# Graph convolution and routed attention, one core: the output tiles of heads 5 and 6 regrouped around the last attention

## The chip, the cores and the metric

The kernel runs on one core of a Trainium2 chip. The metric is the device time of one execution in microseconds; the median of several executions counts. TensorE (PE in the rows), VectorE (DVE), ScalarE (ACT), GpSimd (POOL) and SyncE (SP) each work through a queue of their own in order, and wait for one another on semaphores. SP and POOL issue the DMAs.

## What is computed

```python
x = x + gcn(layernorm(x), edges, W, b)          # 1250 nodes, width 1024
# then, for each of 8 heads (64 wide), with 8 experts per head:
gates = sigmoid(x @ w_gate);  e = argmax(gates)         # one expert per node and head
values = gate * (x @ value_experts[e, h])               # 1024 -> 64
out = causal_softmax(q k^T / 8) @ values                # 1250 x 1250
y   = gate * (out @ output_experts[e, h])               # 64 -> 1024
x  += sum of y over the heads
```

All of it is f32. A product is made from parts (high times high, high times low, low times high) of operands split in two.

## The kernel before, in words

**A head's work** has four stages. *Values* (`values_tile`, L1404): dense products with `ring_hi` and `ring_lo` (L649 to L651), ten tiles of 48 matmuls of 256 columns. *Queries and keys* (`qk_step`, L1517): eight steps of 9 matmuls. *Attention* (`sim_row` L1427, `attend_step` L1194): ten rows i of 128 nodes, widths 256 to 1280. For a row PE makes scores, DVE the maximum (L1983), ACT the exponential (L1031), DVE the scaling (L1996 to L2002); for a pair of rows PE turns the probabilities (L1228), ACT copies their high part (`pT_hi`, L1040), DVE their low part (`pT_lo`, L2008), and PE multiplies by the values (L1220, L1221). *Output* (`y_tile`, L1480): the attention rows are sorted by expert into 17 tiles of 128, and each tile is multiplied by one expert's matrix: four matmuls of 512 columns (L1499, L1500) into two banks, evicted by ACT (first half, L1131) and DVE (second half, L2076) into one of a cycle of y buffers, and added to the rows of `out` in DRAM by an indirect DMA that POOL issues (`scatter_y`, L858, L868).

**The sorting** of a head goes through DRAM: PE folds the rows (`turn_rows`, L1451, L1460), ACT copies them out (`rows_part`, L1102, L1110), POOL scatters them, one indirect DMA for each of 10 blocks (`scatter_row`, L842, L844), SP reads them back sorted in one DMA of 1.1 MB (`load_sorted`, L709, L714), and POOL copies the node numbers out (`take_ids`, L852, L855). PE then turns four sorted tiles at a time (`s_group`, L1470, L1477), which ACT and DVE split (`s_hi_part` L1115, `s_lo_part` L2063).

**The order of the work is written out by hand**, for each engine. For g = 1 to 6 PE runs `values_and_attention(g)` (attention of head g between the steps of the values of head g + 1, L1535), then `output(g - 1)`, with the query and key steps of head g + 1 between its tiles (L1571 to L1586). So the output of head 5 stands beside the queries and keys of head 7. After that comes the last attention (L1588 on; `last_attention` of ACT, L1067, and of DVE, L2030), with all 17 tiles of head 6 between its steps, in rows 3 to 7 (`units_of`, L622); then the sorting of head 7, and its output alone.

**The chunks** of the output experts are loaded by SP into four raw buffers (`load_chunks`, L488) and split by ACT and DVE (`split_hi`, `split_lo`, L534, L548). Before, those of head 6 and 7 go into `last_hi`, `last_lo`, which lie over the inputs of the dense products and so wait until these are done; the last four chunks of head 7 are loaded behind `load_sorted(7)` and split after it.

**Waits that matter.** `y_free` (L615) makes an eviction wait until the scatter that used its y buffer before has landed. `scatter_y` for tile 0 of a head first waits until all scatters of the head before have landed (`sums_sent`, L610), since both add to the same rows. `exps` of row 1 (L1024) waits for the y buffers that overlie `prob`. In the output of head 6 both banks of a y tile are one slot: the four matmuls wait until ACT and DVE have both evicted the tile before. On POOL the ten row scatters of head 6 stand between the y scatters of head 5.

Of the kernel before, what the change touches and what calls it, by code (L numbers as in the profile page):

```python
# [89 lines left out]
LAST_SLOTS = 2 * EXPERTS  # L90
HALF_EXPERTS = EXPERTS // 2
Y_SET, Y_LAST = 6, 10


def is_last(h):

    return h >= HEADS - 2

# [6 lines left out]
def slots_of(stage, h):  # L105

    if stage == "G":
        return [0]
    if stage == "QK":
        return [12, 13]  # L110
    if stage == "O":
        if is_last(h):
            return [16 + EXPERTS * (h - HEADS + 2) + e for e in range(EXPERTS)]
# [3 lines left out]
    return LOW + MID  # L117

# [39 lines left out]
def y_cycle(h):  # L158

    return Y_LAST if is_last(h) else Y_SET  # L160
# [14 lines left out]
def build(nc, x, src, dst, gnn_w, gnn_b, w_q, w_k, w_gate, value_experts, output_experts, out):  # L175
    with ExitStack() as ctx:
# [14 lines left out]
        class Region:  # L191
# [121 lines left out]
        y_set = y_prob + y_own + [at("y_picked", shared_at, [P, D], F32)]  # L313
        y_last = ([at(f"y_lo{i}", ring_lo_at + 4 * D * i, [P, D], F32) for i in range(6)]
                  + [at(f"y_hi{i}", ring_hi_at + 4 * D * i, [P, D], F32) for i in range(4)])
        assert len(y_set) == Y_SET and len(y_last) == Y_LAST
# [6 lines left out]
        r = Region(0)  # L323
        last_hi = r.put("last_hi", [P, LAST_SLOTS, HALF], F32R)
        last_lo = r.put("last_lo", [P, LAST_SLOTS, HALF], F32R)
        last_s_hi = r.put("last_s_hi", [P, 2, JOBS, P], F32R)
        last_s_lo = r.put("last_s_lo", [P, 2, JOBS, P], F32R)
        rows_at = [sorted_at, ring_hi_at + 8 * 4 * HALF, r.next]
        o_rows = [at(f"o_rows{i}", offset, [P, TILES, OROW], F32) for i, offset in enumerate(rows_at)]
        assert r.next + 4 * TILES * OROW <= 8 * KT * NP and 4 * TILES * OROW <= 4 * 4 * HALF  # L330
# [198 lines left out]
        def output_place(h, e):  # L529

            slot = slots_of("O", h)[e]
            return [w[:, slot % 16, :] for w in ((last_hi, last_lo) if slot >= 16 else (ring_hi, ring_lo))]
# [52 lines left out]

        def y_bank(h, j):

            return 0 if h == HEADS - 2 else 2 * ((j + 1) % 2)

        def y_tile_of(h, j):  # L590

            return (y_last if is_last(h) else y_set)[j % y_cycle(h)]

        def s_tiles(h):

            return (last_s_hi, last_s_lo) if is_last(h) else (s_hi, s_lo)
# [18 lines left out]
        def y_free(eng, h, j):  # L615

            b = j % y_cycle(h)
            wait(eng, y_out[b], 16 * y_before(h, j, b))
            if not is_last(h) and j == 5:
# [14 lines left out]
        def chunks_in_output(h):  # L634

            if h + 3 < HEADS:
                return {1 + i: ("V", h + 3, i, i + 1) for i in range(4)}
            return {13 + i: ("O", HEADS - 2, i, i + 1) for i in range(4)}
# [22 lines left out]
        def _(sp):  # L661
# [47 lines left out]
            def load_sorted(h):  # L709

                rows_sent(sp, h)
                wait(sp, s_pe, WORDS * h)
                wait(sp, tok_done, h)
                sp.dma_start(o_sorted[:, :, :], o_dram[h].rearrange("(p j) c -> p j c", j=CAP)).then_inc(sorted_in, 16)  # L714
# [32 lines left out]
        def _(pool):  # L747
# [63 lines left out]
            def routing_consts():  # L811
# [9 lines left out]
                for i in range(JOBS):  # L821
                    pool.memset(digit[:, i:i + 1], float(16 ** i)).then_inc(route_made, 1)
# [29 lines left out]
            def take_ids(h):  # L852

                pool.wait_ge(sorted_in, 16 * (h + 1))
                pool.tensor_copy(tok[:, h % 2, :].unsqueeze(2), o_sorted[:, :, 2 * DH:OROW].bitcast(I32)).then_inc(tok_done, 1)  # L855
# [1287 lines left out]
```

## Time and profile before

| | us |
|---|---|
| median of 3 runs | 1476.03 |
| lowest and highest | 1469.61, 1477.78 |
| the profiled execution | 1472.44 |
| its span in the trace | 1470.7 |

| engine | busy us | share of the span |
|---|---|---|
| PE | 1283.2 | 87% |
| PE weight loads | 1106.2 | 75% |
| DVE | 984.5 | 67% |
| ACT | 628.6 | 43% |
| POOL | 439.6 | 30% |

A row of a timeline gives its start, its length, the engine, the line, the operation with out<-in, and in brackets the idle time before it with what ended it. Times in a trace count from the start of the span. The trace places the output of head 5 with the queries and keys of head 7 at 1264 to 1304 us, the last attention at 1313 to 1410, and the output of head 7 at 1429 to the end.

### The profile page before, as it was taken

The page shows a single profiled execution, that of the slowest core. Times are in us where ns is not written, and L with a number is a line of the kernel's source. Part 1 is how long each engine was busy: PE and PEld are TensorE (multiplying, and loading weights), DVE is VectorE, ACT ScalarE, POOL GpSimd, SP SyncE. Part 2 cuts the span into 40 slices and gives each one's busy share as a digit, 9 for nine tenths or more (in the row PEclk, how much of TensorE's full clock was granted, in tenths as well). Part 3 has the DMA queues.
Part 4 walks back from the last instruction along what each step waited for, and adds up shares of the span by engine and source line. Part 5 has one row for each costly group of instructions (what it writes and reads, how often), then busy time and mean ns, then how long its engine had stood idle before and what let it go on. Part 6 is the DMA issues. An engine that isn't in the chain of part 4 may idle for free.

```text
span 1470.7 us, 24094 instructions
## 1 busy us (share of the span) xinstructions
PE 1283.2 (87%) x8179; PEld 1106.2 (75%) x8180; DVE 984.5 (67%) x1926; ACT 628.6 (43%) x1171; POOL 439.6 (30%) x528
## 2 busy tenths in 40 slices
PE   5678897998899999999999999999999999956744
PEld 4446575787699998987997998898899799834632
DVE  7676887877456665775875676686587667555633
ACT  4667686312311233444434444444443434344432
POOL 4355574000000002006205403601620640363336
PEclk9899999999999999999999999999999999976767
DMA  7000101131704002219417514721831851375428
GB/s 238 1 1 17 42 2 44 72 115 66 262 2 119 15 1 73 85 27 164 121 30 130 144 40 92 140 81 37 150 119 30 143 133 37 69 162 95 68 77 140
DMA packets 127279, 124.43 MB, mean 85 GB/s; under 512 B 99479, under 2 KB 99479, under 8 KB 125111
## 3 DMA queue, kind: packets, MB, share of 16 engines
q0 software_dynamic: 22144, 46.32, 17.9%
q1 hardware_dynamic: 105015, 76.56, 17.8%
q8 instruction: 70, 1.15, 0.3%
q14 instruction: 50, 0.41, 0.1%
HBM read 62.43 MB, written 90.69 MB: 104 GB/s over the span
## 4 chain that ended last, share of the span: by engine, by line
PE 61%; DVE 12%; issue 4%; DMA 2%; ACT 2%; POOL 1%; POOLq 0%; SPq 0%; DVEq 0%; ACTq 0%
PE bank L649 12%; PE bank L651 12%; PE bank L650 12%; PE bank L1346 5%; PE bank L1499 4%; PE bank L1500 4%; DVE rowstat L1983 2%; PE bank L1220 2%; PE bank L1443 2%; PE bank L1444 2%; DVE pT_lo L2008 2%; PE bank L1221 1%; PE bank L1228 1%; DVE picked L1956 1%; PE bank L1460 1%
## 5 line engine op out<-in xcount | busy, mean ns | idle before, releaser
L649 PE MATMUL bank<-ring_hi,xT_hi 128*128 128x256 f32 (+1 forms) x1440 | 452.4, 314 | 6.1 <-DVE y_own L2076 4.0
L651 PE MATMUL bank<-ring_hi,xT_lo 128*128 128x256 f32 (+1 forms) x1440 | 429.2, 298 | 0.0
L650 PE MATMUL bank<-ring_lo,xT_hi 128*128 128x256 f32 (+1 forms) x1440 | 428.5, 298 | 0.0
L649 PEld LDWEIGHTS bank<-ring_hi,xT_hi 128*128 128x128 f32 x1440 | 279.0, 194 | 17.9 <-issue 9.0
L651 PEld LDWEIGHTS bank<-ring_hi,xT_lo 128*128 128x128 f32 x1440 | 277.9, 193 | 7.4
L650 PEld LDWEIGHTS bank<-ring_lo,xT_hi 128*128 128x128 f32 x1440 | 279.0, 194 | 3.5
L868 POOL DMA_INDIRECT out_dram<-y_prob,tok x36 | 56.2, 1562 | 382.7 <-ACT y_prob L1131 372.4
L1040 ACT ACTIVATE pT_hi<-bank 128x512 fp32r<-128x512 f32 x120 | 71.6, 598 | 192.7 <-PE bank L1228 192.7
L1031 ACT ACTIVATE prob<-bank,rowstat 128x256 f32<-128x256 f32 (+4 forms) x80 | 72.1, 901 | 141.8 <-DVE rowstat L1987 138.1
L1983 DVE TENSOR_REDUCE rowstat<-bank 128x1 f32<-128x256 f32 (+4 forms) x80 | 76.3, 954 | 74.1 <-PE bank L1447 73.2
L2008 DVE TENSOR_TENSOR pT_lo<-bank,pT_hi 128x512 fp32r<-128x512 f32 x120 | 80.4, 686 | 40.9 <-ACT pT_hi L1040 40.4
L1707 DVE TENSOR_SCALAR onehot<-iota,now,key_offset 128x320 bf16<-128x320 f16 x320 | 98.5, 371 | 8.1 <-issue 5.7
L868 POOL DMA_INDIRECT out_dram<-y_own,tok x54 | 85.7, 1587 | 26.9 <-issue 13.7
L1220 PE MATMUL bank<-pT_hi,vv 128*128 128x256 f32 x240 | 70.2, 312 | 23.2 <-DVE pT_lo L2008 22.7
L844 POOL DMA_INDIRECT o_dram<-o_rows,row_at x80 | 81.5, 1019 | 24.5 <-issue 20.4
L801 POOL TENSOR_SCALAR dyn<-iota,pool_src 128x128 bf16<-128x128 f16 x92 | 59.4, 656 | 89.3 <-PE bank L1287 87.5
L1265 PE MATMUL bank<-onehot 128*128 128x320 bf16 x320 | 63.2, 309 | 25.4 <-DVE onehot L1707 12.0
L561 DVE TENSOR_TENSOR ring_lo<-raw,ring_hi 128x512 fp32r<-128x512 f32 x89 | 58.7, 689 | 37.5 <-ACT ring_hi L546 37.5
L649 PE MATMUL bank<-xT_hi,ring_hi 128*128 128x512 f32 (+3 forms) x216 | 78.7, 364 | 4.6 <-DVE ring_lo L561 4.0
L546 ACT ACTIVATE ring_hi<-raw 128x512 fp32r<-128x512 f32 x97 | 57.4, 626 | 55.7 <-DMA raw<-L_ffn_value_experts_dram 54.6
L1228 PE MATMUL bank<-ident,prob 128*128 128x128 f32 x480 | 75.5, 283 | 3.1 <-DVE prob L2002 3.1
L650 PE MATMUL bank<-xT_lo,ring_hi 128*128 128x512 f32 (+3 forms) x216 | 77.4, 358 | 0.0
(237 smaller groups left out, 2648.4 us busy)
## 6 DMA issues: line engine op xcount, KB each, us to landing
raw<-L_ffn_value_experts_dram SPq DMA_DIRECT2D x128, 128.0 KB
raw<-_ffn_output_experts_dram SPq DMA_DIRECT2D x128, 128.0 KB
o_dram<-o_sorted SPq DMA_DIRECT2D x8, 1096.5 KB, 7.2
o_sorted<-o_dram SPq DMA_DIRECT2D x8, 1096.5 KB, 5.3
h<-in_x_dram SPq DMA_DIRECT2D x9, 512.0 KB, 5.7
xres<-in_x_dram SPq DMA_DIRECT2D x9, 512.0 KB, 3.3
out_dram<-xres SPq DMA_DIRECT2D x9, 512.0 KB, 2.6
raw<-in_L_gnn_W_dram SPq DMA_DIRECT2D x16, 256.0 KB
```

Source lines behind the costliest of these rows:

```text
L649: return [pe.matmul(acc_ap, w_hi, m_hi_ap, start=start, stop=False), pe.matmul(acc_ap, w_hi, m_lo_ap, start=False, stop=False), pe.matmul( ...
L650: pe.matmul(acc_ap, w_hi, m_lo_ap, start=False, stop=False),
L651: pe.matmul(acc_ap, w_lo, m_hi_ap, start=False, stop=stop)]
L844: pool.indirect_dma_start(o_dram[h][:, :], bass.IndirectOffsetOnAxis(ap=row_at[:, t, h:h + 1], axis=0), rows_of(h)[:, t, :], None).then_in ...
L868: pool.indirect_dma_start(out[:, :], bass.IndirectOffsetOnAxis(ap=tok[:, h % 2, j:j + 1], axis=0), y_tile_of(h, j)[:, :], None, bounds_che ...
L1031: act.activation(prob[:, i % 2, 0:w], bank[:, 2:5, :].rearrange("p b c -> p (b c)")[:, 0:w], ACT.Exp, bias=rowstat[:, 0, i % 2:i % 2 + 1], ...
L1220: pe.matmul(o, vv[:, u, :], pT_hi[:, nj % 2, cols(jj, 2 * P)], start=u == 0, stop=False)
L1228: last = pe.transpose(bank[:, 5 + n % 2, (2 * jj + i) * P:(2 * jj + i + 1) * P], prob[:, i, cols(2 * k + jj)], ident[:, :])
L1346: last = pe.matmul(bank[:, 2 * (t % 2) + n, :], a[:, t % 2, u, :], of[:, u, cols(n, HALF)], start=(begin and u == 0), stop=(end and u == T ...
L1707: return dve.tensor_scalar(to, iota[:, :], of, key_offset[:, b:b + 1], ALU.subtract, ALU.is_equal)
L1983: dve.tensor_reduce(rowstat[:, 2, i % 2:i % 2 + 1], bank[:, 2:5, :].rearrange("p b c -> p (b c)")[:, 0:w], AX_X, ALU.max).then_inc(max_don ...
L2008: dve.tensor_tensor(pT_lo[:, n % 2, :], bank[:, 5 + n % 2, :], pT_hi[:, n % 2, :], ALU.subtract).then_inc(pT_lo_done, 1)
```

## The change

Heads count from 0. The loop over g ends at 5. Then PE runs `values_and_attention(6)`, the eight query and key steps of head 7 with nothing between them, the folding of head 6's rows, and the last attention. Between the last attention's steps stand all 17 tiles of head 5 (rows 1 to 6) and tiles 0 to 7 of head 6 (rows 7 to 10, two each). Tiles 8 to 16 of head 6 follow the folding of head 7's rows, so they stand beside the sorting; then the output of head 7. All tiles beside the attention use banks 0 and 1, and now each pair of matmuls waits for its own bank only.

POOL scatters all ten row blocks of head 6 before any y tile of head 5, the first 8 row blocks of head 7 before y tile 6 of head 6, and the last 2 before y tile 8. From head 5 on the y cycle has 7 buffers (`Y_LAST`), none of which overlies `prob`; before, it was 6 for head 5 and 10 for heads 6 and 7. Head 6's first four chunks go into ring slots, and the chunks of both heads are split at other rows; head 7's last four are loaded before `load_sorted(7)` and split beside tiles 8 to 11 of head 6. Head 7's sorted rows have a buffer of their own (`sorted_last`). The word that holds four tile places has 6 bits for each instead of 4, and the places of heads 6 and 7 are shifted like those of the others (a few small DVE operations more, at the start of the heads).

```diff
-Y_SET, Y_LAST = 6, 10
+Y_SET, Y_LAST = 6, 7
+BESIDE = 8
+        def is_beside(h, j):
+            return h == HEADS - 3 or h == HEADS - 2 and j < BESIDE
         def y_bank(h, j):
-            return 0 if h == HEADS - 2 else 2 * ((j + 1) % 2)
+            if is_beside(h, j):
+                return 0
+            return 2 * (j % 2 if h == HEADS - 1 else (j + 1) % 2)
...
-        def units_of(i):
-            return {3: range(0, 3), 4: range(3, 7), 5: range(7, 11), 6: range(11, 15), 7: range(15, 17)}.get(i, [])
+        first, second = HEADS - 3, HEADS - 2
+        units = {1: [(first, j) for j in range(0, 3)], 2: [(first, j) for j in range(3, 6)],
+                 3: [(first, j) for j in range(6, 9)], 4: [(first, j) for j in range(9, 12)],
+                 5: [(first, j) for j in range(12, 15)], 6: [(first, j) for j in range(15, CAP)],
+                 **{7 + i: [(second, 2 * i), (second, 2 * i + 1)] for i in range(4)}}
+        groups_after = {1: (first, 1), 2: (first, 2), 3: (first, 3), 4: (first, 4), 6: (second, 0), 7: (second, 1)}
+        chunks_at_last = {1: ("O", second, 4, 6), 2: ("O", second, 6, 8),
+                          **{4 + i: ("O", second + 1, i, i + 1) for i in range(4)}}
```

SP, the order of the loads:

```diff
-            load_chunks(sp, "O", HEADS - 2, 0, 4)
+            load_chunks(sp, "O", HEADS - 2)
+            load_chunks(sp, "O", HEADS - 1, 0, 4)
             load_sorted(HEADS - 2)
-            load_chunks(sp, "O", HEADS - 2, 4)
-            load_chunks(sp, "O", HEADS - 1, 0, 4)
+            load_chunks(sp, "O", HEADS - 1, 4)
             load_sorted(HEADS - 1)
-            load_chunks(sp, "O", HEADS - 1, 4)
```

POOL, the order of the scatters:

```diff
             take_ids(HEADS - 3)
-            rows = None
+            scatter_rows(HEADS - 2)
             for j in range(CAP):
                 scatter_y(HEADS - 3, j)
-                if j == 4:
-                    rows = iter(rows_ready(HEADS - 2))
-                if rows:
-                    for t in itertools.islice(rows, 2):
-                        scatter_row(HEADS - 2, t)
             take_ids(HEADS - 2)
             for j in range(CAP):
+                if j == BESIDE - 2:
+                    scatter_rows(HEADS - 1, 0)
+                if j == BESIDE:
+                    scatter_rows(HEADS - 1, 1)
                 scatter_y(HEADS - 2, j)
-            scatter_rows(HEADS - 1, 0)
-            scatter_rows(HEADS - 1, 1)
             take_ids(HEADS - 1)
```

ACT:

```diff
-                if i == 1 and g >= 2:
+                if i == 1 and 2 <= g < HEADS - 1:
                     sums_sent(act, g - 2, (0, 1))
...
+            attention(HEADS - 2, chunks_in_attention(HEADS - 2))
+            split_hi(act, "O", HEADS - 2, 0, 4)
+            for i in range(3):
+                qk_hi_part(HEADS - 1, i)
+            s_hi_part(HEADS - 3, 0)
+            rows_part(HEADS - 2, 0)
+            last_attention(HEADS - 1)
             rows_part(HEADS - 1, 1, 8, TILES)
-            split_hi(act, "O", HEADS - 1, 4)
+            s_hi_part(HEADS - 2, BESIDE // JOBS)
+            output(HEADS - 2, {BESIDE + i: ("O", HEADS - 1, 4 + i, 5 + i) for i in range(4)}, BESIDE)
             s_hi_part(HEADS - 1, 0)
-            output(HEADS - 1, {})
+            output(HEADS - 1)
```

PE, in `y_tile`:

```diff
-                if g == HEADS - 2:
-                    pe.wait_ge(y_act, n)
-                    pe.wait_ge(y_dve, n)
-                elif j >= 2:
+                if g == HEADS - 3 and j == 0:
+                    pe.wait_ge(rows_done, HEADS - 1)
+                if g == HEADS - 2 and j == BESIDE - 2:
+                    pe.wait_ge(rows_done, HEADS)
+                if g == HEADS - 2 and j == BESIDE:
+                    pe.wait_ge(exp_done, 10 * HEADS)
+                if g == HEADS - 2 and j == BESIDE + 1:
+                    pe.wait_ge(rows_done, HEADS + 1)
+                if not is_beside(g, j) and (j >= 2 or g == HEADS - 1):
                     pe.wait_ge(y_act, n - 1)
                     pe.wait_ge(y_dve, n - 1)
                 for i in range(2):
+                    if is_beside(g, j):
+                        pe.wait_ge((y_act, y_dve)[i], n)
```

PE, the order of the work:

```diff
-            for g in range(1, HEADS - 1):
+            for g in range(1, HEADS - 2):
...
+            values_and_attention(HEADS - 2)
+            for k in range(KT):
+                qk_step(HEADS - 1, k)
+            pe.wait_ge(picked_done, 10 * HEADS)
+            turn_rows(HEADS - 2, 0)
+            at_of = {(HEADS - 3, 0): places(HEADS - 3, 0)}
+            pe.wait_ge(exp_done, 10 * (HEADS - 1))
+            s_group(HEADS - 3, 0)
             sim_row(HEADS - 1, 0)
...
                 if i == TILES - 1:
-                    pe.wait_ge(y_act, CAP * (HEADS - 1))
+                    pe.wait_ge(y_act, CAP * (HEADS - 2) + BESIDE - 2)
                     pe.wait_ge(o_done, 5 * HEADS - 1)
                     turn_rows_part(HEADS - 1, 0, 0, 8)
-            pe.wait_ge(y_dve, CAP * (HEADS - 1))
+            pe.wait_ge(y_dve, CAP * (HEADS - 2) + BESIDE)
             pe.wait_ge(o_done, 5 * HEADS)
             turn_rows_part(HEADS - 1, 1, 8, TILES)
-            first = places(HEADS - 1, 0)
             pe.wait_ge(exp_done, 10 * HEADS)
+            second_at = places(HEADS - 2, BESIDE // JOBS)
+            s_group(HEADS - 2, BESIDE // JOBS)
+            output(HEADS - 2, second_at, begin=BESIDE)
+            third_at = places(HEADS - 1, 0)
             s_group(HEADS - 1, 0)
-            output(HEADS - 1, first, {1: lambda: pe.wait_ge(rows_done, HEADS + 1)})
+            output(HEADS - 1, third_at)
```

DVE, the order of the work:

```diff
+            attention(HEADS - 2, chunks_in_attention(HEADS - 2))
+            pick(HEADS - 1, TILES - 1)
+            finish_values(HEADS - 1)
+            split_lo(dve, "O", HEADS - 2, 0, 4)
+            for i in range(3):
+                qk_lo_part(HEADS - 1, i)
+            s_lo_part(HEADS - 3, 0)
+            last_attention(HEADS - 1)
+            s_lo_part(HEADS - 2, BESIDE // JOBS)
+            output(HEADS - 2, {BESIDE + i: ("O", HEADS - 1, 4 + i, 5 + i) for i in range(4)}, BESIDE)
             s_lo_part(HEADS - 1, 0)
```

## Rows read from the trace of the kernel before

**Rows 1.** Windows: length; PE, PEld, DVE, ACT, POOL busy us (count); clock, DMA share, GB/s.
```profile
1263.18:1313.23 50.05, 36.32 (x186) 28.92 (x184) 26.30 (x37) 21.21 (x33) 35.85 (x27) 0.90 0.67 130
1313.23:1326.63 13.40, 6.04 (x21) 4.37 (x22) 8.70 (x22) 5.71 (x13) 2.09 (x3) 0.50 0.63 152
1326.63:1380.72 54.09, 38.45 (x146) 27.34 (x145) 32.39 (x58) 27.04 (x50) 23.82 (x16) 0.77 0.64 104
1380.72:1392.63 11.91, 8.22 (x41) 7.22 (x40) 7.47 (x14) 5.18 (x9) 2.62 (x2) 0.69 0.04 6
1392.63:1410.23 17.60, 13.14 (x68) 11.40 (x67) 7.24 (x12) 6.09 (x10) 8.13 (x9) 0.72 0.09 28
1410.23:1432.33 22.10, 4.96 (x16) 3.80 (x16) 7.04 (x11) 7.20 (x12) 2.32 (x5) 0.55 0.34 107
1432.33:1470.70 38.37, 17.61 (x72) 11.93 (x70) 13.17 (x20) 11.00 (x19) 26.32 (x17) 0.77 0.83 134
```

**Rows 2.** Waits from 1264 us on: waiter, released by, us in total, times, longest.
```profile
PE bank L1477 <- DMA o_sorted<-o_dram: 10.0, 1, 10.0
PE bank L1443 <- DVE y_own L2076: 8.9, 1, 8.9
ACT prob L1031 <- DMA out_dram<-y_prob,tok: 3.3, 1, 3.3
```

**Rows 3.** PE's timeline: end of the values, one query and key step.
```profile
1264.22 0.28 PE L651 MATMUL bank<-ring_hi,xT_lo 128*128 128x256 f32 x1
...
1278.57 0.39 PE L649 MATMUL bank<-xT_hi,ring_hi 128*128 128x512 f32 x1
...
1280.31 0.39 PE L1499 MATMUL bank<-ring_hi,s_hi 128*128 x1
```

**Rows 4.** ACT's and DVE's timelines: copies of queries and keys.
```profile
1296.44 1.22 ACT L1097 ACTIVATE q_st<-bank 64x1280 fp32r<-64x1280 f32 x1
...
1304.41 1.49 DVE L2058 TENSOR_TENSOR kl_st<-bank,kh_st 64x1280 fp32r<-64x1280 f32 x1
...
1307.98 0.85 DVE L2061 CAST kl_st<-kl_st 64x1280 fp32r<-64x1280 f32 x1
```

**Rows 5.** PE's timeline: start of row 2; a y tile and the next, at either clock.
```profile
1321.12 0.79 PE L1443 MATMUL bank<-kh_st,q_st 128*128 128x512 f32 x1 [3.96 <-ACT prob L1031]
...
1331.72 0.79 PE L1499 MATMUL bank<-last_hi,last_s_hi 128*128 x1 [1.07 <-DVE y_lo L2076]
...
1334.85 0.79 PE L1499 MATMUL bank<-last_hi,last_s_hi 128*128 x1 [1.06 <-DVE y_lo L2076]
...
1345.36 0.49 PE L1499 MATMUL bank<-last_hi,last_s_hi 128*128 x1 [0.57 <-DVE y_lo L2076]
...
1347.61 0.49 PE L1499 MATMUL bank<-last_hi,last_s_hi 128*128 x1 [0.57 <-DVE y_lo L2076]
```

**Rows 6.** PE's, then ACT's timeline in row 9 of the last attention.
```profile
1394.99 2.19 PE L1460 MATMUL bank<-fold,oT 128*128 128x64 f32 x16
...
1398.18 0.19 ACT L1031 ACTIVATION_READ_ACCUMULATOR prob<-bank,rowstat 128x1 f32 x1
1398.27 1.01 ACT L1110 ACTIVATE o_rows<-bank 128x1024 f32<-128x1024 f32 x1
```

**Rows 7.** POOL's timeline at the end.
```profile
1399.35 0.39 POOL L837 COPY o_rows<-ids 128x8 int32<-128x8 int32 x1 [15.22 <-ACT o_rows L1110]
...
1410.82 0.19 POOL L837 COPY o_rows<-ids 128x2 int32<-128x2 int32 x1 [0.94 <-ACT o_rows L1110]
...
1434.85 1.55 POOL L868 DMA_INDIRECT out_dram<-y_lo,tok  x1 [0.93 <-ACT y_lo L1131]
...
1462.61 1.54 POOL L868 DMA_INDIRECT out_dram<-y_hi,tok  x1 [0.30 <-issue]
```

**Rows 8.** Median us from issue to landing from 1430 us on; the same of tile y_own from 1264.
```profile
out_dram<-y_lo,tok POOLq DMA_INDIRECT x12, 9.2
...
DMA to landing us min/median/max: 4.8/7.1/13.6
```

More of the change, by code:

```diff
@@ L111, in slots_of @@
     if stage == "O":
-        if is_last(h):
-            return [16 + EXPERTS * (h - HEADS + 2) + e for e in range(EXPERTS)]
+        if h == HEADS - 2:
+            return HIGH + [16 + e for e in range(HALF_EXPERTS)]
+        if h == HEADS - 1:
+            return [16 + HALF_EXPERTS + e for e in range(EXPERTS)]
         return third(h + 1) + third(h + 2)
@@ L117, in slots_of, with far_place, places_of @@
     return LOW + MID
+def far_place(slot):
+    return slot - 16 if slot >= 16 else XT_SLOTS + slot
+def places_of(h):
+    first, second = slots_of("O", h)[0], slots_of("O", h)[HALF_EXPERTS]
+    return (far_place(first), far_place(second)) if is_last(h) else (first, second)
 STAGES = [("W0", 0), ("W1", 0), ("G", 0), ("QK", 0), ("V", 0)]
@@ L158, in y_cycle @@
 def y_cycle(h):
-    return Y_LAST if is_last(h) else Y_SET
+    return Y_LAST if is_end(h) else Y_SET
 def y_before(h, j, b):
@@ L312, in build @@
         y_prob = [at(f"y_prob{i}", prob_at + 1088 + 4 * D * i, [P, D], F32) for i in range(2)]
[L313 to L316, printed above, removed]
+        y_picked = at("y_picked", shared_at, [P, D], F32)
         assert prob_at + 1088 + 8 * D <= prob_at + 8 * NP
@@ L634, in chunks_in_output @@
         def chunks_in_output(h):
-            if h + 3 < HEADS:
-                return {1 + i: ("V", h + 3, i, i + 1) for i in range(4)}
-            return {13 + i: ("O", HEADS - 2, i, i + 1) for i in range(4)}
+            return {1 + i: ("V", h + 3, i, i + 1) for i in range(4)}
         def values_ready(eng, g, t):
@@ L1131, in y_part, with output @@
                 act.activation(y_tile_of(g, j)[:, 0:HALF], bank[:, y_bank(g, j), :], ACT.Copy).then_inc(y_act, 1)
-            def output(h, beside):
-                for j in range(CAP):
+            def output(h, beside={}, begin=0):
+                for j in range(begin, CAP):
                     y_part(h, j)
@@ L1500, in y_tile, with output @@
                     pe.matmul(bank[:, b + i, :], low[:, G % 2, j % JOBS, :], of, start=False, stop=True).then_inc(y_pe[i], 1)
-            def output(g, first, before={}, after={}):
+            def output(g, first, before={}, after={}, begin=0):
                 now_at = first
-                for j in range(CAP):
+                for j in range(begin, CAP):
                     if j in before:
@@ L1570, in _ @@
             pe.wait_ge(routed, 2)
-            for g in range(1, HEADS - 1):
+            for g in range(1, HEADS - 2):
                 begun = []
@@ L1928, in route_words @@
                     mine = place_f[:, h, :]
-                    if h == HEADS - 2:
-                        continue
-                    if h == HEADS - 1:
-                        chain(dve.tensor_scalar(mine, mine, float(EXPERTS), None, ALU.add), route_step)
-                        continue
-                    first, second = slots_of("O", h)[0], slots_of("O", h)[4]
+                    first, second = places_of(h)
                     chain(dve.tensor_scalar(wrap[:, :], mine, 4.0, float(second - 4 - first), ALU.is_ge, ALU.mult), route_step)
@@ L2076, in y_part, with output @@
                 dve.tensor_copy(y_tile_of(g, j)[:, HALF:D], bank[:, y_bank(g, j) + 1, :]).then_inc(y_dve, 1)
-            def output(h, beside):
-                for j in range(CAP):
+            def output(h, beside={}, begin=0):
+                for j in range(begin, CAP):
                     y_part(h, j)
@@ L2110, in _ @@
                 qk_lo_part(1, i)
-            for g in range(1, HEADS - 1):
+            for g in range(1, HEADS - 2):
                 attention(g, chunks_in_attention(g))
```

162 lines of the change are left out of this document (84 added, 78 removed).

## The prediction

> **What bounds the kernel now.** I read four views: the windows, to see which stretches are full; the waits, to see what holds the ends of stages; the timelines of PE, ACT and DVE, for durations and for where a row starts; and POOL's timeline, since POOL issues every scatter. Up to 1263 us PE runs full and the change leaves that part nearly as it is. Behind it lie 207 us, and the windows [rows 1] show three kinds of stretch. From 1263 to 1313 PE is busy 36 of 50 us at a clock of 0.90, and its last 8.9 us are a wait for the eviction of a y tile [rows 2]: PE had finished, but two y buffers were still in flight behind POOL. From 1313 to 1410, the last attention, no engine is full: in the long window PE has 38 of 54 us, DVE 32, ACT 27. The rows pass from engine to engine, and the end is set by that chain. After 1410 PE waits 10.0 us for the sorted rows [rows 2], and from 1432 on POOL is the bound: its y scatters start every 1.85 us, (1462.61 - 1434.85) / 15 [rows 7], with the DMA engines at 0.83 [rows 1]. The span ends 8.1 us after the start of the last scatter (1470.7 - 1462.61).
>
> The sum is made against the profiled execution: span 1470.7 us, its time 1472.44. The median of the runs shown, 1476.03, is 3.6 us above that time, so the difference that I find is taken off the median.
>
> **Step 1, the start of the last attention.** Head 5's tiles and all POOL work between them leave the stretch before it. The values end at about 1264.3 [rows 3], less 0.4 us for four transposes that move: 1264.0. One query and key step is 1.74 us (1278.57 to 1280.31, [rows 3]); eight are 13.9, so 1277.9. They wait for nothing: their chunk is split beside the attention of head 6. While they run, ACT and DVE finish the values and split head 6's first four chunks; both stood in the 50 us before as well, and DVE was busy 26 of them [rows 1] with 17 evictions besides, so they are covered. The scores then need the copies of queries and keys, which have no cover any more: 1.22 on ACT and, behind it on DVE, 1.49 twice (one of the two stands) and 0.85 [rows 4], 5.1, with 0.4 for gaps 5.5. The folding of head 6's rows (20 small matmuls; 16 took 2.2 us, [rows 6]) and four transposes lie beside that on PE. The last attention starts at 1283.4 instead of 1313.2: 29.8 us earlier. Bounds: 27 (gaps and the eviction of head 6's rows in the way on ACT) to 31.
>
> **Step 2, rows 0 to 8 with 21 tiles instead of 17.** Before: 13.4 for rows 0 to 2, 54.1 for rows 3 to 7 with 17 tiles, 11.9 for row 8, together 79.4 [rows 1]. A wait of 3.3 for y buffers over `prob` [rows 2] goes, since no y buffer overlies it: rows 0 to 2 alone would be 10.1, and the last of them, without any tile, took 5.5 (1321.12 to 1326.63, [rows 1, 5]). If rows 3 to 7 without tiles were that long too, 27.5, a tile cost (54.1 - 27.5) / 17 = 1.56 us. Four more tiles: 6.2. Sum: 10.1 + 54.1 + 11.9 + 6.2 = 82.3. The nearest price of a single tile is its cycle in the banks, 2.25 us at 2.4 GHz and 3.13 at 1.2 [rows 5]; from below it is nothing, where a tile lies under a wait of the row, as rows 1 and 2 now offer. So 76 to 89; I take 1.56, as the mean over 17 tiles in the same place. The finer wait on the banks lets the first half start before DVE has finished: at most about 0.5 us a tile, in the lower bound only, since DVE's queue (maximum, chunk splits) mostly comes last. Row 9 starts at 1283.4 + 82.3 = 1365.7, against 1392.6.
>
> POOL must follow. It starts with ten row scatters (1.23 each, 10.5 less the copy over 8, [rows 7]), 13 us, so the first y scatter starts near 1297, and tile 7 of head 5 finds its buffer free when scatter 0 has landed: 7.1 us later, 13.6 at worst [rows 8], at 1304 to 1311. Tile 7 is the second of row 3, due at about 1305. The median hides, the worst costs some 5. After that three tiles a row come slower than 1.85 us each, and POOL keeps up; the landing of all of head 5 before tile 0 of head 6 is scattered delays nothing on PE, for its buffers are free.
>
> **Step 3, row 9 to the rows in SBUF.** Before: exponential done 5.7 us after the row's start (1398.37 against 1392.63, [rows 6]), the eight foldings already made beside it, then ACT copies the rows, 1.0. Now tiles 4 and 5 of head 6 come first, ACT evicts them behind the exponential, and the foldings wait for that: 5.7 + 2.25 (one cycle) + 2.2 + 1.0 = 11.2. POOL has the rows at 1376.9 instead of 1399.35: 22.4 earlier.
>
> **Step 4, POOL to the end.** From there POOL's queue sets the end. Eight row scatters with their copy 10.5 (1399.35 to 1410.82 less 0.94 idle, [rows 7]): 1387.4. Y tiles 6 and 7 at 1.85: 1391.1. By then the last two row blocks are there: PE's row 10 starts near 1375.5, took 10.5 before (17.6 less 7.1 of row 9) and gets two tiles at 1.56, so it ends at 1389.1 and ACT's copy at 1390. Two row scatters with a copy, 2.9: 1394.0. Nine y tiles of head 6: the last starts 8 x 1.85 later, 1408.8. Head 7's first may start only when that has landed: 9.2 us, the median of the end of the trace [rows 8], 1418.0. Before, the wait for the other head's scatters had no price, because head 6 was long done by 1432. Then 16 x 1.85 = 29.6, and 8.1: 1455.7. Under this lie the reading of the sorted rows (10.0 on PE before, now done by about 1404), the splitting of the last four chunks (before, between the sorted rows and the first tile), and 26 tiles on PE with their evictions: 26 x 4 matmuls, of which the last 72 took 18 us in the last window [rows 1], 26 us in all from 1390. That is 15.0 less than 1470.7. Of 22.4 us gained at row 9, 7.4 go back, for nine more tiles and a landing now stand between the sorting and head 7.
>
> At the landing a rule speaks against me. Landing took 7.1 us in the median and 13.6 at worst in the stretch where a read of sorted rows and chunk loads ran beside the y scatters [rows 8], and the new order puts head 7's sorted read beside the nine scatters; 13.6 would make the sum 1460.1. The Trainium skill says so in general ("DMA: Bandwidth & Descriptors", Rules for kernel authors): DMAs issued from different engines share the same 16 DMA engines and interleave. By that rule the sum would be the later one; the trace agrees that landings grow there, but the read is 1.1 MB once, and I keep 9.2.
>
> The few DVE operations added to the routing, and the wider words, cost nothing seen: they lie beside PE's values of head 0. If that cover were gone they would cost under 1 us.
>
> **The rivals.**
> *A: rows and tiles add up in series, and the kernel gets slower.* The row's exponential stands ahead of the evictions in ACT's queue, the scaling behind an eviction in DVE's, in every row now. Rows 1 to 7 at 5.5 each, 38.6; 19 tiles at 3.13, 59.5; row 0 2.9; row 8 11.9 + 6.3: 119.2 instead of 82.3, end at 1492.6, so 1498. With 2.25 a tile it is 100.7 and the end 1474.1. It is slower by over 0.5% from 22.4 us more on, at (22.4 + 82.3 - 53.4) / 21 = 2.44 us a tile. For it: the clock was 0.50 to 0.77 in the first two windows of the attention [rows 1], and light work is now spread over more rows. The clock page of the Trainium skill ("TensorE: Matmul & The Clock Gate", What's actually happening) says that low is the default and activity releases it; by that the price would be nearer 3.13. Against: the same formula gives rows 3 to 7 of before 66 to 81 us, and they took 54.1.
> *B: the gain is paid back in landings.* 13.6 instead of 9.2 before head 7 (4.4) and the gate at tile 7 (5): end near 1465, with a cycle of 7 buffers pressing further in rows 3 to 5, up to 1470. Within 0.5%. For it: the worst landings and the 8.9 us wait fell in just such a stretch. Against: that one also had row scatters between the y scatters.
> *C: the tiles hide.* The empty waits of rows 1 and 2 take theirs, and the halves save 0.5 us on most: step 2 is 73 to 76, end 1446 to 1450, or 1452 to 1456 as a median.
>
> **How the numbers follow.** About 0.5%, 7.4 us, is what a measurement of this kernel can tell from no change. My own sum has 0.58, C 0.14, both faster; B 0.18, same; A 0.10, of which 0.02 same. So faster 0.72, same 0.20, slower 0.08. The time is 1476.03 - 15.0, 1461. The range goes from C's middle, 1452, to the end of B and the cheap end of A, 1476.
>
> **What would show it.** Right: the first score matmul of head 7 near 1283; row 9 near 1366; ACT's copy of eight rows done near 1377; POOL without a gap from there to the last scatter of head 6, then one gap of about 9 us, then scatters every 1.85 us. PE no longer bounds anything after row 10. Wrong: rows 1 to 7 longer than 10 us on average (A); ACT or DVE waiting for y scatters in rows 3 to 6, or a gap of POOL of 13 us before head 7 (B); the gap before head 7 released by the sorted rows or by an eviction, not by a landing, would overthrow step 4.

## The result, and the profile after

The changed kernel took 1457.05 us in the median of 6 runs (1456.64 to 1461.1), the kernel before 1473.13 beside it (6 runs). The ratio is 0.9898, with a 95% interval of 0.9876 to 0.992: faster by 1.0%. I had forecast 1461 and a range of 1452 to 1476. In the traces the span went from 1470.7 to 1454.8 us.

The windows of the trace after, cut where the stages now begin (same columns as [rows 1]):

```profile
1263.18:1283.30 20.12, 17.48 (x105) 15.22 (x104) 13.58 (x18) 10.14 (x13) 0.00 (x0) 0.99 0.18 53
1283.30:1361.21 77.91, 54.02 (x225) 38.14 (x225) 51.49 (x97) 39.80 (x75) 44.22 (x33) 0.83 0.64 126
1361.21:1384.99 23.78, 17.99 (x84) 14.73 (x83) 10.20 (x17) 8.36 (x14) 12.56 (x12) 0.78 0.37 72
1384.99:1415.31 30.32, 17.47 (x63) 11.69 (x63) 14.78 (x23) 14.21 (x25) 18.84 (x16) 0.84 0.77 147
1415.31:1454.80 39.49, 19.92 (x69) 13.38 (x67) 12.71 (x20) 10.21 (x19) 26.37 (x17) 0.76 0.80 130
```

The stretch before the last attention shrank from 50.1 to 20.1 us. Rows 0 to 8 carry four tiles more than before in 77.9 us, 1.5 less than the 79.4 of before. What comes after row 10 grew from 60.5 us to 69.8, with the DMA engines at 0.77 and 0.80 and POOL's scatters close behind one another. Added up against the trace before: the first scores of head 7 come 29.9 us earlier, rows 0 to 8 are 1.5 shorter, from row 9 to POOL's copy of the node numbers it is 11.6 us instead of 6.7, and from there to the end 82.0 instead of 71.4. That leaves 15.9.

PE's timeline after, end of the queries and keys and the first scores of head 7 (it answers to [rows 3]):

```profile
1277.74 0.28 PE L694 MATMUL bank<-xT_hi,ring_lo 128*128 128x256 f32 x1
1277.87 2.34 PE L1507 MATMUL bank<-fold,oT 128*128 128x64 f32 x20
1280.05 0.61 PE L1524 MATMUL bank<-ident,o_sorted 128*128 128x128 f32 x4
1283.30 0.55 PE L1490 MATMUL bank<-kh_st,q_st 128*128 128x256 f32 x1 [2.64 <-issue]
```

The eight steps of queries and keys end at 1277.9 and the scores start at 1283.3. The folding and the transposes of head 5's first group fill half of the wait between them.

ACT's timeline after in row 9 (it answers to [rows 6]):

```profile
1365.73 0.19 ACT L1074 ACTIVATION_READ_ACCUMULATOR prob<-bank,rowstat 128x1 f32 x1
1365.83 0.59 ACT L1175 ACTIVATE y_ring_hi<-bank 128x512 f32<-128x512 f32 x1
1367.51 0.60 ACT L1175 ACTIVATE y_ring_lo<-bank 128x512 f32<-128x512 f32 x1 [1.09 <-PE bank L1554]
1371.71 1.02 ACT L1155 ACTIVATE o_rows<-bank 128x1024 f32<-128x1024 f32 x1 [3.61 <-PE bank L1507]
```

Two evictions of tiles now stand between the exponential and the copy of the rows. PE's timeline and windows of the same row:

```profile
1366.75 0.49 PE L1553 MATMUL bank<-far_hi,last_s_hi 128*128 x1 [3.07 <-ACT y_ring_hi L1175]
...
1368.16 3.52 PE L1507 MATMUL bank<-fold,oT 128*128 128x64 f32 x16 [0.22 <-ACT y_ring_lo L1175]
```

```profile
1366.75:1368.16 1.41, 1.18 (x5) 0.68 (x5) 0.68 (x2) 0.60 (x1) 0.97 (x1) 1.00 0.00 0
1369.00:1370.00 1.00, 1.00 (x7) 1.00 (x6) 0.00 (x0) 0.00 (x0) 0.50 (x1) 0.50 1.12 98
```

PE waited 3.1 us for the first of the two evictions. The 16 foldings took 3.5 us, where they had taken 2.2: the granted clock was 1.00 before them and 0.50 in the middle of them.

POOL's timeline after, from the copy of the node numbers for those rows to the end (it answers to [rows 7]):

```profile
1372.80 0.20 POOL L882 COPY o_rows<-ids 128x8 int32<-128x8 int32 x1 [1.76 <-ACT o_rows L1155]
...
1391.04 1.59 POOL L914 DMA_INDIRECT out_dram<-y_own,tok  x1 [1.34 <-DVE y_own L2126]
1394.57 2.00 POOL L914 DMA_INDIRECT out_dram<-y_own,tok  x1 [1.94 <-DVE y_own L2126]
...
1408.35 1.55 POOL L914 DMA_INDIRECT out_dram<-y_own,tok  x1 [0.30 <-issue]
1409.33 0.79 POOL L900 COPY tok<-sorted_last 128x17 int32<-128x17 int32 x1
1415.31 1.57 POOL L914 DMA_INDIRECT out_dram<-y_own,tok  x1 [5.19 <-ACT y_own L1175]
...
1445.01 1.55 POOL L914 DMA_INDIRECT out_dram<-y_own,tok  x1 [0.30 <-issue]
```

From 1372.8 on POOL hardly rests: its gaps are 1.3 and 1.9 us before tiles 8 and 9 of head 6, and 5.2 between the heads. No wait for the sorted rows of head 7 is left in the trace. But the releaser of the 5.2 us is an eviction, and I had written that this would overthrow step 4. Among the waits of ACT from 1283 us on (total, times, longest) stands:

```profile
ACT y_own L1175 <- DMA out_dram<-y_own,tok: 13.8, 4, 8.7
```

The eviction itself had waited, 8.7 us, for the landing of the scatter that used its buffer before. So two waits for landings were near each other, one for the buffer (head 6's tile 14), one for the whole head (its tile 16), and the trace alone did not tell which set the start.

### The profile page after: what moved, and what is told of

It reads as the page before. It is cut to its first block, busy times and chain, and to the rows that moved or that the text cites. A ratio compares the mean times of both kernels' runs of the same rounds, so it can differ in the third digit from the quotient of the medians.

```text
span 1454.8 us, 24112 instructions
## 1 busy us (share of the span) xinstructions
PE 1286.7 (88%) x8180; PEld 1106.5 (76%) x8180; DVE 985.3 (68%) x1929; ACT 627.6 (43%) x1171; POOL 440.5 (30%) x528
## 4 chain that ended last, share of the span: by engine, by line
PE 60%; DVE 13%; issue 4%; DMA 3%; ACT 2%; POOL 0%; POOLq 0%; DVEq 0%; ACTq 0%; SPq 0%
PE bank L692 12%; PE bank L693 12%; PE bank L694 12%; PE bank L1393 5%; PE bank L1553 4%; PE bank L1554 3%; DVE rowstat L2033 2%; PE bank L1267 2%; PE bank L1490 2%; DMA out_dram<-y_own,tok 2%; PE bank L1491 2%; DVE pT_lo L2058 2%; PE bank L1268 1%; PE bank L1275 1%; DVE picked L2006 1%
## 5 line engine op out<-in xcount | busy, mean ns | idle before, releaser
L914 POOL DMA_INDIRECT out_dram<-y_prob,tok x30 | 46.8, 1558 | 318.7 <-ACT y_prob L1175 310.0
L914 POOL DMA_INDIRECT out_dram<-y_own,tok x72 | 113.7, 1580 | 56.4 <-DVE y_own L2126 20.4
L2126 DVE COPY y_own<-bank 128x512 f32<-128x512 f32 x72 | 49.7, 690 | 57.8 <-PE bank L1554 44.1
```

What stands on the lines that cost most here:

```text
L914: pool.indirect_dma_start(out[:, :], bass.IndirectOffsetOnAxis(ap=tok[:, h % 2, j:j + 1], axis=0), y_tile_of(h, j)[:, :], None, bounds_che ...
```

## The experiments

All times of parts are from one trace each. The first scores stand between 1282.4 and 1285.5 us in the traces of the changed kernel and its variants, so I compare stretches: first scores to row 9, row 9 to the copy of the node numbers on POOL ("the copy", 0.1 us behind ACT's copy of the rows), the copy to the end. Each ratio is to the kernel before, run beside that variant.

| run | first scores to row 9 | row 9 to the copy | copy to head 7's first scatter | copy to the end | ratio to before, 95% |
|---|---|---|---|---|---|
| kernel before | 79.4 | 6.7 | 33.0 | 71.4 | 1 |
| kernel before, chunks loaded earlier | 77.7 | 5.7 | 27.2 | 65.7 | 0.9973 (0.9958 to 0.9989) |
| changed kernel | 77.9 | 11.6 | 42.5 | 82.0 | 0.9898 (0.9876 to 0.992) |
| both banks | 86.9 | 12.2 | 44.4 | 83.6 | 0.9964 (0.9947 to 0.998) |
| DVE twice | 85.6 | 11.9 | 41.5 | 80.6 | 0.995 (0.9933 to 0.9966) |
| PE twice | 83.5 | 10.6 | 42.8 | 82.3 | 0.9934 (0.9911 to 0.9957) |
| more buffers | 77.8 | 11.6 | 42.2 | 81.9 | 0.9899 (0.9876 to 0.9921) |
| head 7 aside | 77.7 | 11.6 | 38.1 | 77.7 | 0.9878 (0.9852 to 0.9904) |
| 3, 3, 2 | 79.8 | 12.2 | 41.4 | 80.9 | 0.9921 (0.99 to 0.9942) |
| 4, 4 | 83.6 | 5.7 | 41.4 | 80.6 | 0.9895 (0.987 to 0.992) |
| late splits | 77.4 | 11.3 | 41.9 | 81.3 | 0.9892 (0.9877 to 0.9908) |
| all together | 82.3 | 5.7 | 40.4 | 80.0 | 0.988 (0.9864 to 0.9896) |
| changed kernel again | 77.7 | 11.5 | 42.4 | 81.5 | 0.9886 (0.9871 to 0.99) |

The rows differ by 1.7 us between the two kernels of before, whose attention is written the same, and by at most 0.5 among the variants of the changed kernel that leave them as they are. So the 1.5 us by which the changed kernel's rows are shorter than those of before are no finding, and neither are a few tenths anywhere in the table.

### The finer wait on the banks

```diff
-                    if is_beside(g, j):
-                        pe.wait_ge((y_act, y_dve)[i], n)
+                    if is_beside(g, j) and i == 0:
+                        pe.wait_ge(y_act, n)
+                        pe.wait_ge(y_dve, n)
```

> The changed kernel, but each tile beside the last attention waits for both of its banks before its first matmul, as the tiles of head 6 did before. Theory H, the finer wait is what made rows 0 to 8 shorter than I forecast (77.9 us in the trace against 82.3): row 9 starts 4 to 8 us later than at 1361.2 and the end moves with it, to 1459 to 1463 in the trace. Theory N, DVE's queue ends last in nearly every tile and the finer wait is hidden: row 9 moves by less than 1.5 us, the end by less than 1.5.

Rows 0 to 8 grew by 9.0 us, above both theories' figures, and the median rose to 1466.2. Theory N falls. The finer wait is worth 9.0 / 21 = 0.43 us a tile. By the ratios it is the larger part of the gain: with both banks waited for, the whole change gives 0.4% instead of 1.0%. PE's timeline in row 1 shows how, first of the changed kernel, then of the one that waits for both banks:

```profile
1286.30 0.77 PE L1553 MATMUL bank<-ring_hi,last_s_hi 128*128 x1
...
1288.72 0.79 PE L1553 MATMUL bank<-ring_hi,last_s_hi 128*128 x1 [0.37 <-ACT y_own L1175]
...
1290.89 0.49 PE L1553 MATMUL bank<-ring_hi,last_s_hi 128*128 x1 [0.47 <-ACT y_own L1175]
```

```profile
1290.54 0.79 PE L1554 MATMUL bank<-ring_hi,last_s_hi 128*128 x1 [1.07 <-DVE y_own L2127]
...
1293.67 0.79 PE L1554 MATMUL bank<-ring_hi,last_s_hi 128*128 x1 [1.06 <-DVE y_own L2127]
```

With the finer wait a tile starts when ACT has evicted the first half, and comes 2.42 and 2.17 us after the one before, the first at the low clock, the second as it rises. With both banks waited for it starts when DVE has evicted the second half, 3.13 us after the one before, as in [rows 5]. Rows 0 to 8 of the slower run, in the windows:

```profile
1284.43:1371.34 86.91, 58.87 (x224) 42.68 (x224) 51.44 (x97) 39.90 (x75) 43.62 (x33) 0.75 0.57 115
```

The clock is part of it: PE waits more between its tiles, it was granted 0.75 instead of 0.83, and as many matmuls kept it busy for 58.9 us instead of 54.0. How much of the 9.0 us that makes, no run separates.

### One copy more on DVE for each tile beside the attention

```diff
+                if is_beside(g, j):
+                    if g > HEADS - 3 or j >= 2:
+                        dve.wait_ge(y_dve, CAP * g + j - 1)
+                    dve.tensor_copy(scrap[:, j % 2, :], bank[:, y_bank(g, j) + 1, :])
                 dve.tensor_copy(y_tile_of(g, j)[:, HALF:D], ...).then_inc(y_dve, 1)
```

> The changed kernel; for the 25 tiles beside the last attention DVE copies its half of the tile once more, to a place that nobody reads: 0.69 us each, 17 us in all, 14.5 of them up to row 9. If DVE's queue carries rows 1 to 8, row 9 starts 11 to 15 us later and the end moves by as much. If a tile's cost lies in PE's bank cycle or in the wait for the exponential, the copies fall into DVE's idle time and row 9 moves by under 5. Step 4 says that the end keeps its distance from ACT's copy of the eight rows (82 us) within 2 us in either case.

Row 9 came 7.7 us later for 14.5 us of copies: between the two theories. About half of what was added reached row 9. Each copy stands ahead of the eviction, so it also holds the tile's second bank longer, and the run does not tell this from DVE's queue. Counted from the first scores the end moved by 6.7, since the copy-to-end stretch got 1.4 shorter. That change of 1.4 is within the 2 us that step 4 allows.

### Twice the matmuls for each tile beside the attention

```diff
+                    if is_beside(g, j):
+                        for _ in range(2):
+                            pe.matmul(..., high[:, G % 2, j % JOBS, :], of, start=True, stop=True)
                     pe.matmul(..., high[:, G % 2, j % JOBS, :], of, start=True, stop=False)
```

> The changed kernel; for the 25 tiles beside the last attention PE makes each half's first product three times instead of once: 8 matmuls a tile instead of 4, 0.94 us more at 2.4 GHz, 1.7 at 1.2, 20 to 36 us of PE up to row 9. If PE is only a guest in the rows (my step 2), most of it fills idle time and keeps the clock up: row 9 moves by under 10 us. If tiles and rows add up in series through PE (rival A), it moves by 20 or more.

Row 9 came 5.6 us later for 84 more matmuls, which I had put at 20 us or more. PE's busy time in the stretch grew by 12.3 us, from 54.0 to 66.3, since the clock was higher. More than half of the added time fell into idle time, and a series of rows and tiles through PE (rival A) does not hold. The windows, first scores to row 9 and row 9 to the copy, of this kernel:

```profile
1283.47:1366.97 83.50, 66.28 (x308) 50.94 (x308) 51.48 (x97) 40.17 (x75) 43.46 (x33) 0.92 0.59 120
1366.97:1377.52 10.55, 7.72 (x44) 6.12 (x43) 5.43 (x10) 3.98 (x7) 2.87 (x3) 1.00 0.38 63
```

With twice the work the clock stood at 0.92 instead of 0.83, and in row 9 at 1.00 instead of 0.81; that row was 1.0 us shorter to the copy although its two tiles had double the matmuls. PE's timeline shows where it was won:

```profile
1374.46 1.93 PE L1507 MATMUL bank<-fold,oT 128*128 128x64 f32 x16
```

The 16 foldings took 1.9 us at the full clock instead of 3.5.

### The kernel before, with the last chunks loaded ahead of the sorted rows

```diff
-            load_chunks(sp, "O", HEADS - 1, 0, 4)
+            load_chunks(sp, "O", HEADS - 1)
             load_sorted(HEADS - 1)
-            load_chunks(sp, "O", HEADS - 1, 4)
```

> The kernel before, with one part of the change alone: SP loads the last four chunks of head 7's output experts ahead of the sorted rows. ACT and DVE then split them while the sorting runs. My step 4 says that these splits stood between the sorted rows and the first tile (8.2 us from the transposes at 1420.4 to the tile at 1428.6): the first tile comes 5 to 6.5 us sooner, POOL's row of scatters starts as much sooner, and the time falls by 5 to 6.5 us, to a ratio near 0.996. Rival: the scatters are held by landings or the chunks come late anyway, and the gain is under 2 us.

The ratio is 0.9973 (0.9958 to 0.9989). PE's timeline there:

```profile
1416.06 1.09 PE L1476 MATMUL bank<-ident,o_sorted 128*128 128x128 f32 x4 [9.67 <-DMA o_sorted<-o_dram]
1418.79 0.79 PE L1498 MATMUL bank<-last_hi,last_s_hi 128*128 x1 [1.65 <-DVE last_s_lo L2068]
```

From the transposes to the first tile it takes 2.7 us instead of 8.2, 5.5 less. From the copy to the first scatter of head 7 it is 27.2 us instead of 33.0. The medians differ by 4.4, a little less than I wrote, and the trace shows the mechanism. (The two spans differ by 9.6 us, since this trace is of the fastest execution.) So this part alone, the move of one load, is worth 0.27% in the kernel before. In the changed kernel these splits stand beside tiles 8 to 11 of head 6, and no wait for the sorted rows is left.

### More y buffers for head 7

```diff
+Y_MORE = 11
...
-    return Y_LAST if is_end(h) else Y_SET
+    return Y_MORE if h == HEADS - 1 else Y_LAST if is_end(h) else Y_SET
+def y_of(h, j):
+    return (j + (Y_LAST if h == HEADS - 1 else 0)) % y_cycle(h)
...
+        y_last = y_last + [at(f"y_more{i}", ring_hi_at + 2 * i * 4 * HALF, [P, D], F32) for i in range(4)]
```

> The changed kernel; head 7's tiles cycle through 11 y buffers instead of 7, and the first four lie where head 5's chunks were, so its tile 0 no longer waits for the buffer of head 6's tile 14. The wait of POOL for all landings of head 6 stays. In the changed kernel POOL's gap before head 7 (5.2 us after the node numbers) was ended by the eviction that waited for that buffer (landed at 1413.7), not by the wait of my step 4. If the landing of head 6's last tile comes last after all (issued at 1408.35, 7 to 9 us to land), the first scatter of head 7 stays within 1 us of 1415.3 and the end within 1 us. If the buffer was the bound, it comes 3 to 5 us sooner.

Now head 7's first four tiles have buffers of their own, DVE evicts them from 1407.2 on, and still POOL's timeline reads:

```profile
1407.30 1.55 POOL L923 DMA_INDIRECT out_dram<-y_own,tok  x1 [0.30 <-issue]
1408.29 0.78 POOL L909 COPY tok<-sorted_last 128x17 int32<-128x17 int32 x1
1413.98 1.57 POOL L923 DMA_INDIRECT out_dram<-y_more,tok  x1 [4.92 <-DVE y_own L2135]
```

The distance from head 6's last scatter to head 7's first is 6.7 us instead of 7.0. So the wait of POOL for the whole head binds, as step 4 had it, and the buffer's landing came at nearly the same time. The row names an eviction as the releaser again, but tile 0, which this scatter sends, had been evicted long before.

### Head 7 added to a tensor of its own

```diff
-                if j == 0:
+                if j == 0 and h < HEADS - 1:
                     sums_sent(pool, h - 1)
-                pool.indirect_dma_start(out[:, :], ...
+                pool.indirect_dma_start((aside if h == HEADS - 1 else out)[:, :], ...
```

With the 11 buffers. Head 7's part is left out of the output.

> As with 11 buffers; besides, head 7's sums are added to a DRAM tensor of their own and POOL does not wait for head 6's landings: head 7 is left out of the output. It prices the wait between the heads. POOL then goes on right after it has read the node numbers, at 1410.4 instead of 1415.3: 4 to 5 us less, if the DMA engines take it; landings grow by what the queue holds. Rival: the DMA engines are the bound at the end (share 0.80 to 1.00 in the trace), and then less than 2 us are gained.

POOL goes on at once, 2.5 us after head 6's last scatter, and the copy-to-end stretch is 77.7 us instead of 81.9: the wait between the heads costs 4.2 in the traces. All of it reaches the end there: the scatters of head 7 still start every 1.86 us, so in that stretch POOL is the bound and not the DMA engines. The medians show less of it, 1453.83 beside 1455.77 with the 11 buffers alone, and their intervals overlap.

### Other places for head 6's eight tiles

```diff
-                 **{7 + i: [(second, 2 * i), (second, 2 * i + 1)] for i in range(4)}}
+                 7: [(second, j) for j in range(0, 4)], 8: [(second, j) for j in range(4, 8)]}
...
-                if j == BESIDE - 2:
-                    scatter_rows(HEADS - 1, 0)
                 if j == BESIDE:
+                    scatter_rows(HEADS - 1, 0)
                     scatter_rows(HEADS - 1, 1)
```

> As 3, 3, 2, but four tiles in row 7 and four in row 8, none in rows 9 and 10, so that the folding of head 7's rows no longer waits for tile evictions (step 3: 11.6 us from the start of row 9 to ACT's copy, 6.7 before the change). Rows 7 and 8 grow by 2.6 to 4.6 us each, row 9 to the copy falls by 4 to 5, POOL saves 3.7 and the gaps. Net 1 to 6 us less than the changed kernel. If the time from row 9 to the copy doesn't fall, step 3 was wrong.

> The changed kernel with head 6's eight tiles beside rows 7, 8 and 9 as 3, 3 and 2 (instead of 2, 2, 2 and 2 in rows 7 to 10); POOL scatters all ten row blocks of head 7 behind tile 7. POOL's queue after ACT's copy of the rows then holds two y tiles less (3.7 us), and tiles 8 and 9 come in time (3.3 us of gaps). Rows 7 and 8 get a tile more each: 1.3 to 2.3 us each. Net 1 to 5 us less. Rival: rows 7 and 8 have no room, and the time is the same or up to 2 us more.

With four and four, row 9 to the copy fell from 11.6 to 5.7 us, which is step 3's account: without tiles ahead of it the folding is done beside the exponential, as before (6.7). The clock has a share in it: the foldings took 1.9 us there. Rows 7 and 8 grew by 5.0 and 1.4 us and the copy-to-end stretch fell by 1.4. In the trace that leaves 1.6 us less; in the median (1456.39, ratio 0.9895 beside 0.9898) no gain shows, so the net of 1 to 6 us that I expected was not confirmed. Row 7 is where the room ends:

```profile
1340.88:1356.03 15.15, 9.55 (x29) 5.68 (x26) 8.16 (x15) 6.84 (x13) 5.71 (x5) 0.65 0.39 62
```

Its first scores stood at 1340.88 and row 8's at 1356.03, with the clock at 0.65 where the changed kernel had 0.86 in that row; two more tiles cost 2.5 each there, about a cycle of the banks. With three, three and two nothing was gained (1458.97): row 9 still waits for two tiles. That expectation missed.

### The chunk splits later, and all of it together

```diff
-output(HEADS - 2, {BESIDE + i: ("O", HEADS - 1, 4 + i, 5 + i) for i in range(4)}, BESIDE)
+output(HEADS - 2, {13 + i: ("O", HEADS - 1, 4 + i, 5 + i) for i in range(4)}, BESIDE)
```

> The changed kernel, but head 7's last four chunks are split beside tiles 13 to 16 of head 6 instead of 8 to 11. In the changed kernel POOL has two gaps of 1.34 and 1.94 us before tiles 8 and 9, the second of them behind a chunk split in DVE's queue. If POOL carries the end from ACT's copy of the rows on, the gap before tile 9 closes, the last scatter of head 6 comes 1.5 to 2.5 us nearer to the first, and the end follows. Rival: the splits then delay the tiles of head 7, and nothing is gained: head 7's tile 0 needs its buffer only when head 6's scatters have landed, so I give this little.

> All that was found to shorten a part, together: four tiles each in rows 7 and 8 (from ACT's copy of the rows to the end 80.6 us instead of 82.0), 11 y buffers for head 7 (0.3 us), the late splits (1.5 to 2.5). If POOL's queue from the copy on carries the end, the copy-to-end stretch is 77.5 to 79.5 us and the time 1 to 4 us below the changed kernel's. Rival: rows 7 and 8, 6 us longer with four tiles, take it back: within 1 us.

> The changed kernel as it stands, for a comparison on the same chip: ratio to the kernel before 0.988 to 0.992.

POOL's timeline with late splits:

```profile
1388.96 1.60 POOL L914 DMA_INDIRECT out_dram<-y_own,tok  x1 [0.30 <-issue]
1390.86 1.56 POOL L914 DMA_INDIRECT out_dram<-y_own,tok  x1 [0.30 <-DVE y_picked L2126]
...
1403.94 1.55 POOL L914 DMA_INDIRECT out_dram<-y_own,tok  x1 [0.30 <-issue]
1404.92 0.78 POOL L900 COPY tok<-sorted_last 128x17 int32<-128x17 int32 x1
1413.66 1.57 POOL L914 DMA_INDIRECT out_dram<-y_own,tok  x1 [7.95 <-ACT y_own L1175]
```

Both gaps closed, and head 6's last scatter came 32.2 us after the copy instead of 35.6, 3.4 sooner. The next wait took 2.8 of them back: 9.7 us between the heads instead of 7.0. The windows, nine tiles of head 6, with the splits beside tiles 8 to 11 (the changed kernel) and with late splits:

```profile
1391.04:1408.35 17.31, 11.81 (x46) 7.60 (x45) 12.17 (x19) 10.35 (x18) 13.24 (x9) 0.97 0.95 187
```

```profile
1388.96:1403.94 14.98, 8.41 (x34) 5.23 (x32) 11.10 (x18) 10.26 (x18) 12.54 (x9) 0.94 0.93 203
```

The DMA engines were busy for 0.95 and 0.93 of the stretch, with the scatters and the read of 1.1 MB. Issued faster, the scatters landed later after their issue. Their landing went from 7.3 us to 10.1, in the median of y_own in the two views of DMA issues:

```profile
sorted_last<-o_dram SPq DMA_DIRECT2D x1, 1096.5 KB, 5.9
out_dram<-y_own,tok POOLq DMA_INDIRECT x5, 7.3
```

```profile
sorted_last<-o_dram SPq DMA_DIRECT2D x1, 1096.5 KB, 8.3
out_dram<-y_own,tok POOLq DMA_INDIRECT x5, 10.1
```

From the copy to head 7's first scatter only 0.6 us was gained. My expectation that POOL's queue carries this stretch fell: it does from the copy to tile 8 and in head 7, and between them the landings take most of a gain back. That the DMA engines are at their limit there is likely but not shown: at the share of 0.93 they moved 203 GB/s, at 0.95 only 187, and with all changes together, at nearly the same pace of scatters, the gap between the heads was 8.0 us and not 9.7. That kernel's copy-to-end stretch was 80.0 us, where I had expected 77.5 to 79.5.

All changes together gave 1455.28 beside 1456.98 for the changed kernel on the same chip. That is 1.7 us, and the two intervals overlap; I count it as no better than level, and it is the lowest of the kernels here that compute all heads.

## Why the prediction was right, step by step

| | forecast | measured |
|---|---|---|
| first scores of head 7 | 1283.4 | 1283.3 |
| scores to row 9 (step 2) | 82.3 | 77.9 |
| row 9 to the rows' copy (step 3) | 11.2 | 11.6 |
| copy to head 6's tile 8 | 17.1 | 18.2 |
| nine tiles | 14.8 | 17.3 |
| to head 7's first scatter | 9.2 | 7.0 |
| to its last | 29.6 | 29.7 |
| to the end | 8.1 | 9.8 |
| end | 1455.7 | 1454.8 |

The end of the trace was met within 1 us, and part of that is luck. Rows 0 to 8 were 4.4 us shorter than forecast, what follows the rows' copy 3.2 us longer, and the two offset each other. The sum of 1461 also counts nothing for the finer wait. The kernel that matches it, with both banks waited for, ran at 1466.2 and gave 0.4%, where the sum has 1.0%: without a term that I had left in a bound, the forecast would have been too low by about 10 us, going by the ratios. Two smaller things: 1476.03, from which I took the difference, was 2.9 above the median that the kernel before had beside the changed one, and the upper end of my range leaves out A's cheap end, which is 1474.1 as a span and 1479 as a median.

**Step 1** held in its terms: the steps ended at 1277.9, and the copies without cover took 5.4.

**Step 2** had a term of the wrong size. It had the rows 2.9 us longer than before (82.3 for 79.4), and they were 77.9; with both banks waited for they were 86.9. I priced a tile at 1.56 us and kept the finer wait on the banks as a lower bound, because DVE's queue "mostly comes last". With both banks waited for, a tile costs (86.9 - 10.1 - 27.5 - 11.9) / 21 = 1.78 by the same formula, and the finer wait takes off 0.43. The ground that I gave was true, but the step from it was wrong. With both banks waited for, PE waited for an eviction in 11 places, in 8 of them DVE's (10.8 us) and in 3 ACT's (11.9 us). DVE did come last more often, and just there the first half can start earlier on the bank that ACT has freed.

**Step 3** held, 11.6 for 11.2, though the foldings took 3.5 for my 2.2, and the cycle ahead of them 1.4 for my 2.25. Without the tiles it is 5.7.

**Step 4** named the right queue and the right wait. Three sizes in it missed and partly offset one another. I had overlooked that tiles 8 and 9 come late, behind the transposes, their split and the chunk splits: 3.3 us of gaps. The last scatter's landing took 9.8 instead of 8.1. And I had the landing behind head 6's last scatter as a fixed 9.2 us, where it is not fixed: 7.0 in the changed kernel, 9.7 with late splits. I wrote that an eviction as the releaser of that gap would overthrow the step. It was named as the releaser, and the runs with more buffers and with head 7 aside showed that the landings of head 6 set the wait: my test was a poor one.

The sharing that the Trainium skill states ("DMA: Bandwidth & Descriptors", Rules for kernel authors) did not decide the forecast: the price that I had set beside it, a landing of 13.6 us, did not come, and the wait was 7.0, shorter even than my 9.2. With the sorted read beside the scatters the DMA share was 0.95, and the late splits' landings of 10.1 us agree with the sharing: there the sorted read itself took 8.3 us instead of 5.9.

**Rival A** was refuted where it was to be tested: 84 more matmuls, 12.3 us of PE's busy time, moved row 9 by 5.6, and rows 1 to 7 were 9.3 us on average, under the 10 that I gave as its mark. The order in ACT's queue that it names is there: in rows 3, 5, 7 and 9 PE waited 5.2, 4.0, 3.5 and 3.1 us for an eviction that stood behind the exponential. Its clock did not come: 0.83 in the rows, above 0.77 and 0.50 before. More matmuls raised it to 0.92, which agrees with the Trainium skill ("TensorE: Matmul & The Clock Gate", What's actually happening), that activity releases the low clock. **Rival B** did not come: no wait of ACT or DVE for a y scatter stands in rows 3 to 6, and the gap before head 7 was 7.0. **Rival C** was half right. The halves of the banks saved the 0.5 us a tile that it gave them, nearly. But the tiles did not hide in rows 1 and 2: rows 0 to 2 took 19.9 us (1283.3 to 1303.2) with six tiles, (19.9 - 10.1) / 6 = 1.6 a tile.

Not tried: what the first step alone gives, since the start of the attention and the tiles in it cannot be moved apart without another order.

## What to carry to other kernels

When work moves from ahead of a latency-bound stage into it, price it by what such work costs in that stage now, mean over many, and then look at what the mean hides. Here, letting each pair of matmuls wait for its own bank instead of both was worth more than all the moved work together. When an issuing queue ends the kernel, follow it backwards to the last place where it waited for data, and take out what stands ahead of that data. But a gap closed there can come back as a longer landing: here 2.8 us of the 3.4 did, with the DMA engines busy for 0.93 of the time.

## What I had not expected of the hardware

More PE work made part of a row shorter. With the first products of each tile made three times, row 9 to the rows' copy took 10.6 us instead of 11.6, with the granted clock at 1.00 instead of 0.81, because the foldings no longer fell to the low clock. And the landing of the last scatter is longer at the end of the kernel, 9.8 us against 8.1 before, with the same 17 scatters at the same pace; what made it so I did not find out.
